# A fused cross-attention and mixture-of-experts kernel: its first stage by halves of x, and attention steps at other places in the order

### What does this kernel compute?

```python
q = (query @ q_w.T + q_b); k = (key @ k_w.T + k_b); v = (value @ v_w.T + v_b)
q = apply_rope(q) * d ** (-0.5); k = apply_rope(k)
scores = einsum(q, k_win)              # keys from pos - 64 to pos, masked beyond 77
probs = exp(scores - max) / sum
x = x + (probs @ v_win) @ o_w.T + o_b  # query is layernorm(x)
h = layernorm(x)
logits = h @ gate_w.T                  # softmax, top 2 of 8, weights normalised, x 2.5
g = silu(einsum('td,edf->etf', h, w_gate)) * einsum('td,edf->etf', h, w_up)
y = einsum('te,etd->td', combine, einsum('etf,efd->etd', g, w_down))
x = x + y + (silu(h @ sw_gate) * (h @ sw_up)) @ sw_down
```

### What does the change do?

The first stage takes group 0's turned x in two halves of 256 columns, each with its own high and low parts, logits and first products. Chunk 0's gate and up weights (256 columns) are loaded and split ahead of its down weights, which go with chunk 1. The repeated last context rows are made on ScalarE instead of loaded. The attention rows' deviations come from GpSimd instead of ScalarE, and their normalisation comes behind the keys on VectorE. Their transposes and the query products move from ahead of the loop to steps 4 and 5; on VectorE the ranks follow hidden product 1, the combine weights and the query rotation follow hidden product 2. The combine weights are turned at steps 9 and 2 x 14 + 5 instead of 5 and 2 x 14 + 4; the first scores come at step 9 instead of 8. The last turned probabilities move from step 22 to 21, and context blocks 4, 5 and 6 stand together at step 22, before the first output projection; on VectorE the divisions come before unit 8's low part. The hunks left out adapt counters of semaphores and the host's arrays.

```diff
--- before.py
+++ after.py
...
@@ -191,7 +192,13 @@
         ld_xT, ld_xg = sem("ld_xT"), sem("ld_xg")
         comb_stored = sem("comb_stored")
         ld_spread = [sem(f"ld_spread{i}") for i in range(len(PIECES) + 1)]
-        W_LOADS = [(0, 1), (1, 3), (3, 6), (6, 10), (10, NCH)]
+        W_LOADS = [(0, 0, 2 * P), (1, 2 * P, 2 * CW), (2, 2 * CW, 4 * CW), (4, 4 * CW, 6 * CW), (6, 6 * CW, 10 * CW),
+                   (10, 10 * CW, NCH * CW)]
+        w_cols, wall_cols = w[:].rearrange("p c n -> p (c n)"), wall.rearrange("p c n -> p (c n)")
+        w_split = [w_[:].rearrange("p c n -> p (c n)") for w_ in (w_hi, w_lo)]
+
+        def split_cols(c):
+            return slice(2 * P * min(c, 1) if c < 2 else c * CW, 2 * P if c == 0 else (c + 1) * CW)
         ld_w = [sem(f"ld_w{i}") for i in range(len(W_LOADS))]
         stored, idle_zeroed = sem("stored"), sem("idle_zeroed")
         dve_raw, pool_raw = sem("dve_raw"), sem("pool_raw")
@@ -236,11 +243,15 @@
         def x_tile(t):
             return xob[:, t + int(t >= OB), :]
 
+        def x_bank(g, cols):
+
+            return bank[3] if g == 0 and cols == HALVES[1] else att[0]
+
         def gate_bank(m):
 
-            if m in (1, 3):
-                return att[1]
-            if m == EXP_UNIT:
+            if m == 1:
+                return att[0]
+            if m in (2, EXP_UNIT):
                 return att[1]
             return att[0] if m > NCH and (m - NCH) % 2 else gate_ps
 
...
@@ -377,12 +389,13 @@
             pool.wait_ge(ld_xf, 16)
             add_ob(5, 7)
             pool.wait_ge(ld_c1, 16)
-            pool.wait_ge(xn_ready, 4)
             pool.wait_ge(ld_keys, 16)
             then(nc.gpsimd.tensor_copy(gw_hl[:, 0:E], aw["gw"]))
             nc.gpsimd.tensor_tensor(gw_hl[:, E:2 * E], aw["gw"], gw_hl[:, 0:E].bitcast(F32), ALU.subtract).then_inc(pool_gw, 1)
+            pool.wait_ge(xn_ready, 4)
             weights_low(0)
             weights_low(1)
+            make_rstd(NT, NT + 3)
             weights_low(2)
             block_keys()
             weights_low(3)
@@ -412,18 +425,20 @@
         def _(act):
             act.dma_start(xob[:, slots(5, 7), :], x[:, slots(5, 7), :]).then_inc(ld_xg, 16)
             act.dma_start(attw_sb[:, AW_PARTS[0]:AW_PARTS[1]], attw[:, AW_PARTS[0]:AW_PARTS[1]]).then_inc(ld_keys, 16)
-            act.dma_start(w[:, 0:1, :], wall[:, 0:1, :]).then_inc(ld_w[0], 16)
+            act.dma_start(attw_sb[:, AW_PARTS[1]:AW_PARTS[2]], attw[:, AW_PARTS[1]:AW_PARTS[2]]).then_inc(ld_values, 16)
+            act.dma_start(w_cols[:, 2 * P:2 * CW], wall_cols[:, 2 * P:2 * CW]).then_inc(ld_w[1], 16)
             act.dma_start(c2_sb[:], c2).then_inc(ld_c2, 16)
             act.dma_start(attw_sb[:, AW_PARTS[2]:], attw[:, AW_PARTS[2]:]).then_inc(ld_queries, 16)
 
             def weights_high(c):
-                if c in [a for a, _ in W_LOADS]:
-                    act.wait_ge(ld_w[[a for a, _ in W_LOADS].index(c)], 16)
-                nc.scalar.copy(w_hi[:, c, :], w[:, c, :]).then_inc(w_hi_ready, 1)
-
-            def xT_high(g):
-                act.wait_ge(xT_ps, g + 1)
-                nc.scalar.copy(xT_hi[:, g, :], att[0][:, :]).then_inc(xT_hi_ready, 1)
+                firsts = [load[0] for load in W_LOADS]
+                if c in firsts:
+                    act.wait_ge(ld_w[firsts.index(c)], 16)
+                nc.scalar.copy(w_split[0][:, split_cols(c)], w_cols[:, split_cols(c)]).then_inc(w_hi_ready, 1)
+
+            def xT_high(g, cols=slice(0, GT), n=3):
+                act.wait_ge(xT_ps, n)
+                nc.scalar.copy(xT_hi[:, g, cols], x_bank(g, cols)[:, cols]).then_inc(xT_hi_ready, 1)
 
             def xrT_copy():
                 act.wait_ge(xrT_ps, 1)
@@ -485,8 +500,19 @@
 
                 act.wait_ge(rstd_ready, n)
                 for i, t in enumerate(tiles):
-                    act.wait_ge(xn_centred, n + i)
+                    act.wait_ge(xn_centred, n - 1 + i)
                     nc.scalar.activation(xn[:, t, :], xn[:, t, :], ACT.Copy, scale=rstd[:, t:t + 1]).then_inc(xn_scaled, 1)
+
+            def repeat_far_ctx():
+
+                act.wait_ge(ld_keys, 16)
+                last_ctx = aw["ctxT"].rearrange("p (b k) -> p b k", b=NB)[:, :, None, KEY2:S_CTX]
+                nc.scalar.copy(far_ctx[:].rearrange("p (b h k) -> p b h k", b=NB, h=H2),
+                               last_ctx.to_broadcast([P, NB, H2, NK2])).then_inc(far_ctx_ready, 1)
+
+            def xn1T_copy():
+                act.wait_ge(xn1T_ps, 1)
+                nc.scalar.copy(xn1T[:], down_ps[0][:, 0:NQ]).then_inc(xn1T_ready, 1)
 
             def deviation(a, b, n):
                 act.wait_ge(var_ready, n)
@@ -498,17 +524,14 @@
             act.wait_ge(ld_c1, 16)
             deviation(3, 5, 1)
             deviation(5, 7, 2)
+            repeat_far_ctx()
             weights_high(0)
-            xT_high(0)
-            deviation(NT, NT + 3, 3)
-            act.wait_ge(sd_ready, 3)
-            nc.scalar.activation(sd[:, NT + 3:NT + 4], sd[:, NT:NT + 1], ACT.Exp)
+            for h, cols in enumerate(HALVES):
+                xT_high(0, cols, h + 1)
             weights_high(1)
+            nc.scalar.activation(sd[:, NT + 1:NT + 2], sd[:, NT:NT + 1], ACT.Exp)
             weights_high(2)
             route_exp(0)
-            act.wait_ge(xn1T_ps, 1)
-            nc.scalar.copy(xn1T[:], down_ps[0][:, 0:NQ]).then_inc(xn1T_ready, 1)
-            weights_high(3)
             for m in range(2 * NCH):
                 if m == EXP_UNIT:
                     far_exp(0)
@@ -522,6 +545,9 @@
                     ctxT_copy(1)
                     ctxT_copy(2)
                 silu(m)
+                if m == 1:
+                    xn1T_copy()
+                    weights_high(3)
                 for i in (2 * m, 2 * m + 1):
                     if i == 2 * EXP_UNIT - 1:
                         hidden_high(EXP_UNIT - 3)
...
@@ -592,17 +618,22 @@
                 for i, t in enumerate(tiles):
                     last = nc.vector.tensor_scalar(xn[:, at + i, :], x_tile(t), mv[:, at + i, 0:1],
                                                    rstd[:, at + i:at + i + 1], ALU.subtract, ALU.mult)
-                    if at < NT:
-                        last.then_inc(xn_ready, 1)
-                return last
+                    last.then_inc(xn_ready, 1)
 
             def add_ob(a, b):
                 return nc.vector.tensor_tensor(xob[:, slots(a, b), :], xob[:, slots(a, b), :],
                                                ob[:, None, :].to_broadcast([P, b - a, D]), ALU.add)
 
-            def xT_low(g):
-                dve.wait_ge(xT_hi_ready, g + 1)
-                nc.vector.tensor_tensor(xT_lo[:, g, :], att[0][:, :], xT_hi[:, g, :].bitcast(F32),
+            def attention_rows():
+
+                dve.wait_ge(rstd_ready, 1)
+                for t in range(NT, NT + 3):
+                    last = nc.vector.tensor_scalar(xn[:, t, :], x_tile(t - NT), mv[:, t, 0:1], rstd[:, t:t + 1], ALU.subtract, ALU.mult)
+                last.then_inc(xn1_ready, 1)
+
+            def xT_low(g, cols=slice(0, GT), n=3):
+                dve.wait_ge(xT_hi_ready, n)
+                nc.vector.tensor_tensor(xT_lo[:, g, cols], x_bank(g, cols)[:, cols], xT_hi[:, g, cols].bitcast(F32),
                                         ALU.subtract).then_inc(xT_lo_ready, 1)
 
             def route_parts(g):
@@ -779,14 +810,13 @@
             norm_stats([5, 6], 5)
             normalise([3, 4], 3)
             normalise([5, 6], 5)
+            for h, cols in enumerate(HALVES):
+                xT_low(0, cols, h + 1)
             dve.wait_ge(ld_xa, 16)
             norm_stats([0, 1, 2], NT)
-            xT_low(0)
-            normalise([0, 1, 2], NT).then_inc(xn1_ready, 1)
             route_shift(0)
             keys()
-            route_rank(0)
-            route(0)
+            attention_rows()
 
             for m in range(2 * NCH):
                 if m == NCH:
@@ -801,28 +831,33 @@
                         if step == "turn_probs":
                             probT_copy(n)
                             if n == 5:
-                                hidden_low(EXP_UNIT)
+                                ctx_norm(0)
                             if n in (2, 3):
                                 hidden(EXP_UNIT + n - 2)
                             if n == 2:
                                 dve.wait_ge(pool_added, 2)
                                 norm_stats([7], 7)
                                 centre([7], 4)
-                        if step == "context" and n in (2, 5, 6):
-                            ctx_norm((2, 5, 6).index(n))
-                            if n == 6:
+                        if step == "context" and n in (5, 6):
+                            ctx_norm((5, 6).index(n) + 1)
+                        if step == "project":
+                            add_attention(n)
+                            if n == 0:
```

(143 more changed lines are left out.)

### What does the profiler show before the change?

One profiled execution on the slowest core, in us unless ns is written; L12 is line 12 of the kernel. 1 busy time (PEld: TensorE's weight loads), 2 busy tenths in 40 slices (PEclk: granted clock), 3 DMA queues, 4 the chain that ended last, 5 costly groups with the idle time before them and its releaser, 6 DMA issues.

```text
span 91.2 us, 1595 instructions
## 1 busy us (share of the span) xinstructions
PE 84.5 (93%) x504; PEld 61.3 (67%) x504; DVE 78.4 (86%) x166; ACT 56.5 (62%) x110; POOL 57.6 (63%) x55
## 2 busy tenths in 40 slices
PE   4998999999998999999969999899999999999960
PEld 1375767858664886776736768587788867887750
DVE  4395899999999996999999978898939799998970
ACT  0644998896577999328427386997244474458600
POOL 0305199587996999798937892000079998699300
PEclk9999999999999999999999999999999999999999
DMA  2999992049850000000000000001898200000003
GB/s 60 310 289 403 416 408 101 7 108 329 358 228 27 0 0 0 0 7 0 0 0 7 0 4 0 0 4 53 305 407 297 95 0 0 7 0 0 0 0 115
DMA packets 4056, 9.90 MB, mean 109 GB/s; under 512 B 576, under 2 KB 2368, under 8 KB 3792
## 3 DMA queue, kind: packets, MB, share of 16 engines
q1 hardware_dynamic: 3184, 8.75, 27.1%
q10 hardware_dynamic: 864, 1.05, 3.4%
HBM read 9.25 MB, written 0.56 MB: 108 GB/s over the span
## 4 chain that ended last, share of the span: by engine, by line
PE 58%; DVE 22%; DMA 6%; issue 5%; POOL 3%; SPq 1%; ACT 1%; DVEq 1%; POOLq 0%
PE bank L911 10%; PE bank L870 8%; PE bank L872 8%; PE bank L871 7%; DMA xob<-x_tiles 6%; PE bank L918 5%; DVE hid_lo L733 4%; DVE raw L726 4%; DVE rden L695 3%; PE trio L872 2%; PE trio L871 2%; PE trio L870 2%; POOL hid L369 1%; DVE probT L688 1%; DVE stats L576 1%
## 5 line engine op out<-in xcount | busy, mean ns | idle before, releaser
L369 POOL TENSOR_TENSOR hid<-raw,spread 128x512 f32<-128x512 f32 x22 | 34.5, 1587 | 14.5 <-DMA spread<-comb_rows 11.9
L733 DVE TENSOR_TENSOR hid_lo<-hid,hid_hi 128x512 fp32r<-128x512 f32 (+1 forms) x27 | 27.5, 1020 | 0.1
L337 POOL TENSOR_TENSOR w_lo<-w,w_hi 128x384 fp32r<-128x384 f32 x14 | 15.4, 1102 | 4.5 <-ACT w_hi L422 4.5
L726 DVE TENSOR_TENSOR raw<-sg,bank 128x512 f32<-128x512 f32 x22 | 15.0, 681 | 2.9 <-ACT sg L470 1.5
L872 PE MATMUL bank<-xT_hi,w_lo 128*128 128x512 f32 (+1 forms) x44 | 17.5, 397 | 0.0
L871 PE MATMUL bank<-xT_lo,w_hi 128*128 128x512 f32 (+1 forms) x44 | 17.4, 396 | 0.0
L870 PE MATMUL bank<-xT_hi,w_hi 128*128 128x512 f32 (+1 forms) x42 | 17.2, 409 | 0.0
L470 ACT ACTIVATE sg<-bank 128x512 f32<-128x512 f32 (+1 forms) x18 | 10.7, 594 | 10.4 <-PE bank L872 10.4
L477 ACT CAST hid_hi<-hid 128x512 fp32r<-128x512 f32 (+1 forms) x27 | 16.5, 614 | 0.8 <-POOL hid L369 0.8
L911 PE MATMUL bank<-hid_hi,w_hi 128*128 128x512 f32 (+1 forms) x26 | 10.7, 412 | 0.0
L918 PE MATMUL bank<-hid_lo,w_hi 128*128 128x512 f32 (+1 forms) x26 | 10.5, 402 | 0.0
(11 more groups left out here) (194 smaller groups left out, 144.0 us busy)
## 6 DMA issues: line engine op xcount, KB each, us to landing
spread<-comb_rows SPq DMA_DIRECT2D x2, 1024.0 KB, 8.0
w<-wall SPq DMA_DIRECT2D x2, 768.0 KB, 9.0
spread<-comb_rows SPq DMA_DIRECT2D x2, 768.0 KB, 5.5
spread<-comb_rows SPq DMA_DIRECT2D x4, 256.0 KB, 3.7
w<-wall SPq DMA_DIRECT2D x1, 576.0 KB, 7.7
xob<-x_tiles SPq DMA_DIRECT2D x2, 192.0 KB, 4.2
w<-wall SPq DMA_DIRECT2D x1, 384.0 KB, 6.6
outT<-xrT SPq DMA_DIRECT2D x3, 128.0 KB, 6.0
```

Source lines behind the costliest of these rows:

```text
L337: nc.gpsimd.tensor_tensor(w_lo[:, c, :], w[:, c, :], w_hi[:, c, :].bitcast(F32), ALU.subtract).then_inc(w_lo_ready, 1)
L369: nc.gpsimd.tensor_tensor(hid[:, m % 4, :], raw[:, m % RAW, :], spread[:, min(c - NSH, E), :], ALU.mult).then_inc(scaled, 1)
L726: nc.vector.tensor_tensor(dst, sg[0:wc, m % 3, :], up_ps[m % 2][0:wc, :], ALU.mult).then_inc(prod_done, 1)
L733: nc.vector.tensor_tensor(hid_lo[0:wc, m % 4, :], hid[0:wc, m % 4, :], hid_hi[0:wc, m % 4, :].bitcast(F32), ALU.subtract).then_inc(lo_done, 1)
```

### How long did it take before?

| | us |
|---|---|
| median of 3 runs | 92.82 (92.81 to 93.2) |
| the profiled execution | 92.96, span 91.2 |
| PE busy | 84.5 |
| DVE busy | 78.4 |
| POOL busy | 57.6 |
| ACT busy | 56.5 |
| DMA, mean | 109 GB/s |

### What happened to the run time?

The kernel now needs 6.2% more time.

The changed kernel takes 98.44 us (median of 4, 97.91 to 98.97) against 92.81 us of the kernel before beside it: a ratio of 1.062, 95% interval 1.053 to 1.071. Timed again on another chip it takes 96.69 us against 92.48 to 93.06 us, a ratio of 1.043 (1.035 to 1.051). So part of the first figure varies with the chip or the run, and a loss of about 3.8 us or more is there in both.

What follows compares the result with a forecast made beforehand. The prediction took TensorE and VectorE together to bound the kernel from about 12 us to the end. It summed 92.82 + 1.3 (front) - 1.2 (middle and second combine weights) = 92.9 us, range 91.3 to 94.1.

Steps and rivals of the forecast that it cites:

- the front: Start of the kernel up to the first hidden products and router: booked at +1.3 us as a whole, not the sum of its parts.
- VectorE's list: VectorE in the front: about 1 us lost waiting for the SiLU and 0.1 to 0.2 in halved operations, booked +0.9 us.
- the gain in the middle: Context blocks back to back, division before the low parts: removes the 0.89 us wait; with the 0.33 us, 1.2 us.
- The prediction's first step: From about 12 us to the end: an earlier product pays only if VectorE also gets through its list earlier.
- The first hidden product at 13.5 us: VectorE in the front: hidden products wait for the SiLU, yet start near 13.5 us in place of 14.80.
- The router, from 14.89 to about 18 us: Router's combine weights: ready at about 18 us instead of 14.89, their turning moved from before unit 3 to unit 4.
- the copy landing near 25: Broadcast copy that releases GpSimd: lands near 25 us instead of 22.06, and GpSimd's scaling and weight splits slip with it.
- the 1.6 us put down for it: Slack behind the router's later combine weights and copy: about 1.6 us, absorbing part of the 3 us delay.
- The second combine weights half a unit later: Turning the second combine weights half a unit later: removes a 0.33 us wait, counted as time on the path.

### Why was the prediction wrong?

Forecast were 92.9 us, within 91.3 to 94.1; measured were 98.44 us, and 96.69 us on a second chip. The step that failed is the front: it was put at +1.3 us, with +0.9 us for VectorE's list, and VectorE lost 2.4 to 3.85 us there. It had taken the lateness of the first hidden product for a wait for the SiLU, and left out that instructions moved beside GpSimd's work take longer. The second step that failed is the gain in the middle, which did not come.

**What set the end.** Over the kernel before, the changed one and the variants whose profiles had the full clock, the span ended 70.2 to 71.3 us after VectorE began the first triple of row maxima of the attention (one instruction for three blocks of scores), whatever had been moved ahead of it. In the kernel before that was at 20.96 us, in the changed kernel at 24.81 us. So 3.85 of the 4.9 us that the span grew were lost by then. This is the main cause: VectorE comes late to the attention's maxima. The other 1.1 us come behind it: 71.1 to 71.3 us were left where the router's ranks stood behind the first hidden products, 70.2 to 70.7 us where they stood ahead of them as before. The prediction's first step, that an earlier product pays only if VectorE gets through its list earlier, held: unit 1's gate started at 11.71 instead of 12.95 us and nothing came of it.

**The mis-sized term: VectorE's list, +0.9 us.** It measured +2.4 us in the execution in which the value weights landed early and +3.85 us in the other. The three normalisations of the attention rows were moved from a stretch in which GpSimd was idle to one in which it splits weights and spreads keys, and took 2.45 instead of 0.86 us, each of the last two starting only when a GpSimd instruction ended. With the ranks put back ahead of them, which also moved them past GpSimd's work, they took 0.85 us. Written as another instruction in the same place, they took 2.57 us. Put back ahead of the router's shift, they took 1.84 us, as the change had also moved a GpSimd split of weights to there. Of the 1.96 us that VectorE was busy longer these 1.6 us are the largest piece. What they are worth in the kernel's time isn't shown. In the kernel with the ranks put back, where they were gone, VectorE was idle 1.5 us more, as its products waited for TensorE and the SiLU behind the later rows. With the rows put back ahead of the router's shift VectorE saved 0.6 us on them, and the time stayed at 96.7 us.

**The first hidden product at 13.5 us, behind a wait for the SiLU,** came at 15.06, and at 13.65 us where the value weights had landed early. VectorE did not wait for unit 0's SiLU, which was done at 14.09 us, but was at the attention rows until 15.14 us; the wait appeared, at 1.28 us, only when the rows were put back ahead of the router's shift. The load of the value weights, moved to the third place of another queue, had not been costed: TensorE waited for it 1.21 us until 7.53 us. With the x transposes put ahead of those projections, the kernel took 96.54 us; but the changed kernel with an early landing took nearly the same (96.69 us). It is a cost of some executions: between the two profiled ones it makes about 1.5 us of the span.

**The router, from 14.89 to about 18 us, and the copy landing near 25.** Measured were 19.62 us for the combine weights and 27.40 us for the first scaling; with the early load 18.21 and 25.92 us. The step was right in kind, and slack absorbed a part, as forecast, though the 1.6 us put down for it rested on no row: with the rows' path and the ranks back the kernel took 95.68 us, with the rows' path alone 96.68 us, so the place of the ranks and combine weights is worth 1.0 us. One wait of it was overlooked: turned right ahead of the first scores, the combine weights held these up, and TensorE waited 0.62 us for their copy. So +1.3 us for the whole front was too little.

**The middle, -0.89 us,** for the wait for the context copy. No run shows a gain from it. With only the middle of the change in the kernel before, its one run with the full clock took 92.75 us against 93.11 and 93.2 us, and in its profile the last projections started 1.15 us earlier, while VectorE added the result to x at 49.59 us instead of 49.61. The wait for the context copy became a wait of 1.66 us for the scaled rows. The prediction read a wait on TensorE's list as time on the path, though it had said that VectorE was as full.

**The second combine weights half a unit later, -0.33 us.** The wait for them went. But the first scaling that needs their copy to all partitions started 14.2 us behind the last transposes instead of 13.15 us, and TensorE waited 0.83 us for a low part of a scaled hidden tile. It reads, in the timeline of the changed kernel:

```profile
71.31 1.30 POOL L381 TENSOR_TENSOR hid<-raw,spread 128x512 f32<-128x512 f32 x1 [11.81 <-DMA spread<-comb_rows]
...
72.64 0.62 ACT L492 CAST hid_hi<-hid 128x512 fp32r<-128x512 f32 x1 [1.09 <-POOL hid L381]
...
73.30 1.68 DVE L764 TENSOR_TENSOR hid_lo<-hid,hid_hi 128x512 fp32r<-128x512 f32 x1 [0.89 <-ACT hid_hi L492]
...
75.03 0.50 PE L994 MATMUL bank<-hid_lo,w_hi 128*128 128x512 f32 x1 [0.83 <-DVE hid_lo L764]
```

From the last transposes to the end it is 38.4 us before (91.2 less 52.76) and 39.0 us in the changed kernel (96.1 less 57.11). That last wait, of 0.67 to 1.02 us, is in the profile of every kernel with the later turning and in neither profile with the turning as before; the step was not undone alone, so that it is the cause is likely and not shown.

**What stays open.** The shares in the front were not brought to a full sum. With the rows' path, the ranks, the query products and the first scores all back, and only the halves of x, the loads, the later attention steps and the later second combine weights left, one run with the full clock still took 94.57 us, 1.020 of the kernel before. In its profile the rows took 1.91 us; that and the second combine weights would make about 1.05 and 0.6 us of the 1.9, which is argued and not shown. The halves of x and the loads were never undone. Keeping GpSimd off the rows with all else as changed was not tried, nor were the query products and their transposes put back on their own.

### What carries over to other kernels?

When VectorE instructions are moved, look at what GpSimd does at the new place: the same three took 0.85 us beside an idle GpSimd and 2.45 us beside a busy one, and the profile counts the difference as busy time. Where the busiest list is full, follow a gain through it to its next instruction before booking it: projections that were 1.15 us earlier here were added 0.02 us earlier. And look for a milestone behind which the rest runs at a nearly fixed distance (here the first triple of maxima, 70.2 to 71.3 us before the end): it splits a loss into what came ahead of it and what came behind. A shorter instruction ahead of the milestone needn't move it, as waits can fill the gap: here 1.8 us less of work brought 1.5 us more of waiting.

### What did the runs show of the hardware?

The landing of the value weights' load of 64 KB differed by over a microsecond between executions: it took 5.8 us from its issue in one profile of the changed kernel and 4.1 us in the other. TensorE started on the weights at 7.53 and at 5.75 us, and all behind it moved by about 1.5 us.

Some VectorE instructions take longer beside a GpSimd one, and the profile shows the difference as busy time: three normalisations took 0.85 us beside an idle GpSimd and 2.45 us beside a busy one. The hidden product, which reads one of its two inputs from PSUM, does not: two took 1.27 us beside a busy GpSimd in the kernel before and 1.27 us beside an idle one in the changed kernel. Changing the instruction from one tensor and two per-partition scalars to two tensors did not free it: 2.57 against 2.45 us. The Trainium skill, page "SBUF — State Buffer", section "SBUF: two separate sides", names an instruction with two SBUF inputs as one that the lock holds beside a GpSimd instruction that reads SBUF, as the two here do; the 2.57 us agree.
